# Masking six of a head's 32 units on ScalarE instead of VectorE

## The chip, the cores and the metric

The kernel runs on one core of a Trainium2 chip. The metric is the time of one execution on the device, in microseconds (us). The engines are TensorE (PE: matrix products; PEld is its loading of weights), VectorE (DVE), ScalarE (ACT), GpSimd (POOL) and SyncE (SP, which issues the DMAs). Each engine works through its own instruction queue in order; they meet through semaphores.

## The reference

A small vision transformer of one layer on 64 images, all in fp32. Each image gives 64 tokens (a Haar wavelet transform, resized and projected) and a class token, so 65 tokens of 64 channels. Then comes attention with a position bias (8 heads), and then a second block, in which the time goes: a product-key memory. It is, for each of 8 heads and each token,

```
sim = q_pk . pk_keys                  # 2 x 64 scores
scores, idx = top_k(sim, 16)          # on both sides
score = scores[0][:, None] + scores[1][None, :]      # 16 x 16 sums
final_scores = softmax(top_k(score, 16))
k = sum(final_scores * keys_table[index]);  v = sum(final_scores * values_table[index])
```

followed by a causal attention of the 65 tokens with these k and v, and a projection. A head's table has 4096 rows.

## The kernel before

**No gather.** The kernel forms the weight of every one of the 4096 rows of a head's table: exp(score of the row) where the row is among the best 16 and zero elsewhere, and multiplies the table with these weights. A token's scores are shifted beforehand so that the 16 best sums are at or above zero and the others below it. A weight is then exp(a) if a >= 0 and 0 if a < 0, with a = the sum of two shifted scores.

**Tiling.** The images go in ten passes of 5, 7, 7, 7, 7, 7, 7, 7, 5, 5 images, so a pass has 325 or 455 tokens. A pass has 8 heads, a head 32 units of 128 table rows: 80 heads and 2560 units in all. One unit g goes through four operations:

- `spread_scores(g)` (L652): TensorE writes the sums a of 128 rows and all tokens of the pass into one of NA = 3 buffers in PSUM.
- `exp_unit(g)` (L836): ScalarE writes exp(a) to one of RING = 4 buffers `wts` in SBUF.
- `mask_unit(g)` (L1019): VectorE multiplies that by (a >= 0), in place, and reads a from PSUM again.
- `add_rows(g)` (L664): TensorE adds table rows times weights to the head's result. This product in fp32 is two matmul instructions in the trace.

**Order.** All engines walk the same slots (`slots()`, L265), one per unit; a slot's unit within its head is called u below. In slot g TensorE issues `spread_scores(g + 2)`, then `add_rows(g - 1)`. The first reuses the buffer of unit g - 1, so both wait for the mask of unit g - 1. ScalarE and VectorE have unit g itself in slot g, ahead of what else the slot holds. That else is written out by hand:

- The next head's scores, in tiles of up to 128 tokens (3 or 4 tiles per head). A tile starts at u = 28, 0, 4 and 8; the steps follow at fixed distances (constants of L66): the best 16 on VectorE (`best16`, L983 to L987, at 2, 3 and 5), candidates on GpSimd (at 6), the best 24 of them on VectorE (`top24`, L996 to L1005, at 8 to 12), the shift on GpSimd (`threshold`, L417 to L427, at 13), the sum of exponentials on ScalarE (`partition_sum`, L811, at 14), a rounded copy there (L818, at 15) and the copy of the transposed scores (L826, at 19).
- The causal attention with the result of the previous head (`attend`: L1039 at u = 4, L1043 at 5, L1046 at 9, L1054 at 17 on VectorE; L842 at 7, L845 at 8, L848 at 14 on ScalarE).
- The next pass's first block (`front`): its layer norms, its projections and one attention head in every 17 slots (L930, L935, L942, L954 on VectorE; L782, L788 on ScalarE; L386, L392 on GpSimd).

Of the kernel before, what the change touches and what calls it, by code (L numbers as in the profile page):

```python
# [24 lines left out]
ACT = mybir.ActivationFunctionType  # L25
# [9 lines left out]
CH = NK * NK // 128  # L35
# [13 lines left out]
UNITS = HEADS * CH  # L49

NA, ACC, TK, AT, FR = 3, 3, 5, 6, 7
RING = 4
# [17 lines left out]
QK, VAL, NRM, ATT = LN1 + 11, LN1 + 14, LN1 + 17, LN1 + 28  # L70
PERIOD = 17

GROUPS = CH * H // 4
FOLD = ROWS


def tile_at(g, step):

    return TILE_START.get(g - step)
# [7 lines left out]
def turned(g):  # L87

    return sum(1 for start in TILE_START if start + TURN < g)


def task_at(p, q, step):
# [50 lines left out]
def build(nc, d):  # L143
    with ExitStack() as ctx:
        def sb(name, shape, dt=F32):
            return ctx.enter_context(nc.sbuf_tensor(name, shape, dt))

        def sem(name):
            return ctx.enter_context(nc.semaphore(name))
# [26 lines left out]

        a_ready, e_ready, w_ready, out_done, kv_ready = (
            sem("a_ready"), sem("e_ready"), sem("w_ready"), sem("out_done"), sem("kv_ready"))

        xh_ready, h_moved = sem("xh_ready"), sem("h_moved")  # L180
        s2_mm, s2_add, s2_red, s2_sub, s2_exp = sem("s2_mm"), sem("s2_add"), sem("s2_red"), sem("s2_sub"), sem("s2_exp")
# [32 lines left out]
        wts = sb("wts", [128, RING, TP])  # L214
# [35 lines left out]
        ps = ctx.enter_context(nc.psum_tensor("ps", [128, 8, 512], F32))  # L250
# [5 lines left out]
        def tokens(p):  # L256
            return PASSES[p] * L
# [7 lines left out]
        def slots():  # L265

            for g in range(-H * CH, UNITS + CH):
                k = g // CH
                yield g, k, g % CH, k // H + 1, g % (H * CH)
# [196 lines left out]
        def _(pe):  # L466
# [126 lines left out]
            def fold(q):  # L593

                g = (q - FOLD) // 2
                h, c = g // (CH // 4), 4 * (g % (CH // 4))
                if (q - FOLD) % 2 == 0 and 0 <= g < GROUPS:
                    pe.wait_ge(tables_in[h], 16 * 16)
# [6 lines left out]
                h = g // (CH // 4)  # L605
                if (q - FOLD) % 2 == 1 and 0 <= g < GROUPS:
                    pe.wait_ge(fold_copied, g + 1)
# [7 lines left out]
            def scores(g, k, t):  # L615
# [7 lines left out]
                if k == 0:  # L623
                    pe.wait_ge(fold_copied, GROUPS)
                if k % H == 2:
# [16 lines left out]
            def spread_scores(g):  # L642

                k, c = g // CH, g % CH
                if c == 0:
                    pe.wait_ge(st_ready, TILE_BASE[k + 1])
                if c == CH // 2:
                    pe.wait_ge(st_copied, 64 * (k + 1))
                if g >= NA:
                    pe.wait_ge(w_ready, g - NA + 1)  # L650
                t, q = tokens(k // H) + 1, c % QUADS
                mm(ps[0:128, g % NA, 0:t], spread[:, q * 128:(q + 1) * 128], st[:, k % 2, ORDER[c // QUADS], 0:t],  # L652
                   start=True, stop=True).then_inc(a_ready, 1)

            def add_rows(g):

                k, c = g // CH, g % CH
                pe.wait_ge(w_ready, g + 1)
                if g == 0:
                    pe.wait_ge(fold_out, GROUPS)  # L660
                if c == 0 and k >= 2:
                    pe.wait_ge(kv_ready, k - 1)
                t, i = tokens(k // H), QUADS * ORDER[c // QUADS] + c % QUADS
                mm(ps[0:128, ACC + k % 2, 0:t], table[:, k % H, i, :], wts[:, g % RING, 0:t],  # L664
                   start=(c == 0), stop=(c == CH - 1)).then_inc(out_done, 1)
# [54 lines left out]
        def _(act):  # L720
            A = nc.scalar.activation
# [72 lines left out]
            def fold(q):  # L794
                g = (q - FOLD - 1) // 2
                if (q - FOLD) % 2 == 1 and 0 <= g < GROUPS:
                    act.wait_ge(fold_turned, g + 1)
# [31 lines left out]
            def exp_unit(g):  # L829
                act.wait_ge(a_ready, g + 1)  # L830
                if g == 0:
                    act.wait_ge(fold_mm, GROUPS)
                if g >= RING:
                    act.wait_ge(out_done, g - RING + 1)
                t = tokens(g // (H * CH))
                A(wts[:, g % RING, 0:t], ps[0:128, g % NA, 0:t], ACT.Exp).then_inc(e_ready, 1)  # L836

            def attend(a, u):
                n = PASSES[a // H]
# [13 lines left out]
            for g, k, u, p, q in slots():  # L853
                if 0 <= g < UNITS:
                    exp_unit(g)
                if tile_at(g, OUT):
                    h, t = tile_at(g, OUT)
                    scores(TILE_BASE[h] + t, TILE[h // H])
                if tile_at(g, ZSUM):
                    h, t = tile_at(g, ZSUM)  # L860
                    partition_sum(TILE_BASE[h] + t, TILE[h // H])
                if tile_at(g, HIGH):
                    h, t = tile_at(g, HIGH)
# [11 lines left out]
        def _(dve):  # L875
# [87 lines left out]
            def fold(q):  # L963
                g = (q - FOLD - 4) // 2
                if (q - FOLD) % 2 == 0 and 0 <= g < GROUPS:
                    h, c = g // (CH // 4), 4 * (g % (CH // 4))
                    dve.wait_ge(fold_mm, g + 1)
                    V.tensor_copy(table[:, h, c:c + 4, :].rearrange("p c n -> p (c n)"), ps[0:128, ACC + g % 2, :])\
                        .then_inc(fold_out, 1)
# [19 lines left out]
            def top24(n, tt, step):  # L989

                if step == 0:
                    dve.wait_ge(cand_ready, n + 1)
                    if n >= SCR:
                        dve.wait_ge(st_mm, n - SCR + 1)

                    V.tensor_reduce(stat[0:tt, n % SCR, 0:1], best[0:tt, n % 2, :, :].rearrange("p s k -> p (s k)"),  # L996
                                    AX.X, ALU.max, apply_absolute_value=True)
                else:
                    dve.wait_ge(top_ready, 5 * n + step)
                i = step // 2  # L1000
                src = cand[0:tt, :] if step < 2 else cand_rest[0:tt, :]
                if step % 2 == 0:
                    V.max(top[0:tt, n % SCR, 8 * i:8 * i + 8], src).then_inc(top_ready, 1)  # L1003
                else:
                    V.match_replace(cand_rest[0:tt, :], top[0:tt, n % SCR, 8 * i:8 * i + 8], src, LOWEST)\  # L1005
                        .then_inc(top_ready, 1)

            def invert_sum(k, t):
                n, tt = TILE_BASE[k] + t, TILE[k // H]
                dve.wait_ge(z_ready, n + 1)  # L1010
                if k >= 2 and t == 0:
                    dve.wait_ge(rz_put, 16 * (k - 1))
                V.reciprocal(rz[0:tt, k % 2, t:t + 1], stat[0:tt, n % SCR, 2:3]).then_inc(rz_ready, 1)

            def mask_unit(g):

                dve.wait_ge(e_ready, g + 1)
                t = tokens(g // (H * CH))
                V.scalar_tensor_tensor(out=wts[:, g % RING, 0:t], in0=ps[0:128, g % NA, 0:t], scalar=0.0,  # L1019
                                       in1=wts[:, g % RING, 0:t], op0=ALU.is_ge, op1=ALU.mult).then_inc(w_ready, 1)  # L1020

            def take_sum(k):

                dve.wait_ge(out_done, CH * (k + 1))
                dve.wait_ge(rz_in, 16 * (k + 1))
                if k >= 1:
                    dve.wait_ge(v2_mm, k)
                t = tokens(k // H)
                V.tensor_tensor(kv[:, 0:t], ps[0:128, ACC + k % 2, 0:t], rz_row[:, k % 2, 0:t], ALU.mult)\
                    .then_inc(kv_ready, 1)  # L1030
# [24 lines left out]
                        .then_inc(ffn_added, 1)  # L1055

            for g, k, u, p, q in slots():
                if 0 <= g < UNITS:
                    mask_unit(g)
                if k >= 1 and u == 1:  # L1060
                    take_sum(k - 1)
                if tile_at(g, ZINV):
                    invert_sum(*tile_at(g, ZINV))
                for step in reversed(range(5)):
                    if tile_at(g, TOP + step):
                        h, t = tile_at(g, TOP + step)
                        top24(TILE_BASE[h] + t, TILE[h // H], step)
                for step in (1, 2, 3):
                    if tile_at(g, BEST[step - 1]):
                        h, t = tile_at(g, BEST[step - 1])  # L1070
                        best16(TILE_BASE[h] + t, TILE[h // H], step)
                if k >= 1:
                    attend(k - 1, u)
                if 0 <= k < HEADS and k % H == 0:
                    if u == 6:

                        if k >= 1:
                            dve.wait_ge(s2_mm, k)
                        V.tensor_copy(xh[0:C, 0:tokens(k // H)], xf[:, 0:tokens(k // H)]).then_inc(xh_ready, 1)
                    if u == 20:  # L1080

                        if k >= 1:
                            dve.wait_ge(y_mm, k // H)
                        V.tensor_copy(h_sb[:, 0:tokens(k // H)], hf[:, 0:tokens(k // H)]).then_inc(h_moved, 1)
                if p < len(PASSES):
                    front(p, q)
                if p == 0:
                    fold(q)
# [47 lines left out]
```

## Time and profile before

| | |
|---|---|
| time, median of 3 | 3224.49 us (3223.86 to 3225.56) |
| the profiled execution | 3226.79 us, its span 3225.0 us |
| PE busy | 3121.5 us (97%) |
| DVE busy | 2430.2 us (75%) |
| ACT busy | 1826.3 us (57%) |
| POOL busy | 1109.1 us (34%) |
| granted TensorE clock | 0.994 of full speed |

Busy time is the share of the span in which an engine executes; a busy PE is not a PE at its peak, since matmuls are pipelined and their ends modelled. Weight loads (PEld) are shorter than matmuls and run ahead of them, so a wait of TensorE shows best as idle time ahead of a weight load, put down to the one that ended it. "Issue" as a releaser is time in which the engine waited for nothing that the profile shows.

### The profile page before, as it was taken

How to read it: one execution, taken by the hardware profiler on the slowest of the kernel's cores; microseconds unless marked ns; L12 is line 12 of the kernel's file. 1: busy time of each engine (PE TensorE's matmuls, PEld its weight loads, DVE VectorE, ACT ScalarE, POOL GpSimd, SP SyncE). 2: the span in 40 equal slices, each digit the busy share in tenths (PEclk: the TensorE clock that was granted, in tenths of full speed). 3: DMA queues.
4: the chain of work that ended last, by engine and by line, in shares of the span. 5: the costliest groups of instructions: out<-in, count | busy, mean ns of one | idle time of the engine just before them, and what ended most of it. 6: DMA issues, size and time to landing. Idle time of an engine off the chain costs nothing.

```text
span 3225.0 us, 56578 instructions
## 1 busy us (share of the span) xinstructions
PE 3121.5 (97%) x16716; PEld 2030.7 (63%) x16716; DVE 2430.2 (75%) x8690; ACT 1826.3 (57%) x4759; POOL 1109.1 (34%) x2712
## 2 busy tenths in 40 slices
PE   7889999999999999999999999999999999999998
PEld 7856665665566556655665566556655665676666
DVE  3567777877787778777878787877777887677776
ACT  3455555555555555556555655565556555555555
POOL 1124333433343334333433243334333333333331
PEclk9999999999999999999999999999999999999999
DMA  9010110001000100010001100100010001010110
GB/s 217 20 25 17 17 32 15 16 16 33 10 19 19 24 19 18 19 24 19 18 19 23 20 18 19 23 20 19 18 22 20 18 19 21 18 25 17 26 25 18
DMA packets 91702, 80.85 MB, mean 25 GB/s; under 512 B 56001, under 2 KB 86916, under 8 KB 91396
## 3 DMA queue, kind: packets, MB, share of 16 engines
q1 hardware_dynamic: 91396, 77.23, 11.5%
q8 instruction: 136, 2.23, 0.3%
q14 instruction: 170, 1.39, 0.2%
HBM read 38.64 MB, written 1.20 MB: 12 GB/s over the span
## 4 chain that ended last, share of the span: by engine, by line
PE 76%; DVE 11%; ACT 5%; issue 4%; POOL 3%; DMA 0%; SPq 0%; ACTq 0%; POOLq 0%; DVEq 0%
PE ps L664 43%; PE ps L652 15%; DVE wts L1019 5%; ACT wts L836 2%; PE ps L611 2%; PE ps L628 2%; PE ps L562 2%; PE ps L677 2%; PE ps L637 1%; PE ps L693 1%; PE ps L580 1%; DVE top L1003 1%; ACT L836 1%; PE ps L602 1%; PE ps L682 1%
## 5 line engine op out<-in xcount | busy, mean ns | idle before, releaser
L664 PE MATMUL ps<-wts,table 128*128 128x455 f32 (+1 forms) x5120 | 2204.4, 513 | 0.0
L1019 DVE SCALAR_TENSOR_TENSOR wts<-ps,wts 128x455 f32<-128x455 f32 (+1 forms) x2560 | 1460.6, 580 | 596.7 <-ACT wts L836 581.2
L652 PE MATMUL ps<-st,spread 128*128 128x456 f32 (+1 forms) x2560 | 1354.7, 529 | 63.2 <-DVE wts L1019 58.8
L836 ACT ACTIVATE wts<-ps 128x455 f32<-128x455 f32 (+1 forms) x2560 | 1234.1, 514 | 212.6 <-PE ps L652 207.6
L664 PEld LDWEIGHTS ps<-wts,table 128*128 128x128 f32 x5120 | 942.9, 190 | 173.1 <-issue 96.9
L652 PEld LDWEIGHTS ps<-st,spread 128*128 128x128 f32 x2560 | 484.2, 189 | 519.7 <-DVE wts L1019 395.0
L401 POOL TENSOR_TENSOR cand<-best 114x64 f32<-114x64 f32 (+1 forms) x296 | 86.7, 293 | 1048.3 <-DVE best L987 1047.5
L811 ACT ACTIVATE cand_e<-top,stat 114x16 f32<-114x16 f32 (+1 forms) x296 | 91.1, 308 | 372.3 <-POOL stat L424 371.3
L807 ACT ACTIVATE sc<-ps 114x128 f32<-114x128 f32 (+1 forms) x296 | 82.2, 278 | 373.3 <-PE ps L628 373.1
L417 POOL TENSOR_SCALAR stat<-top 114x1 f32<-114x1 f32 (+1 forms) x296 | 79.4, 268 | 404.7 <-DVE top L1003 399.9
L826 ACT ACTIVATE st<-ps 128x228 fp32r<-128x228 f32 (+1 forms) x296 | 105.0, 355 | 142.2 <-PE ps L637 141.1
L433 POOL TENSOR_TENSOR parts<-sc,parts 114x128 f32<-114x128 f32 (+1 forms) x296 | 135.1, 456 | 137.3 <-ACT parts L818 136.4
L637 PEld LDWEIGHTS ps<-ident,parts 114*128 114x128 f32 (+1 forms) x592 | 83.8, 142 | 124.2 <-issue 96.3
L392 POOL TENSOR_TENSOR scratch<-scratch,red 65x455 f32<-65x455 f32 (+1 forms) x80 | 70.4, 880 | 235.7 <-DVE red L935 235.7
L427 POOL TENSOR_SCALAR sc<-sc,stat 114x64 f32<-114x64 f32 (+1 forms) x296 | 137.8, 466 | 29.2
L1003 DVE MAX8 top<-cand_rest 114x8 f32<-114x100 f32 (+1 forms) x592 | 147.5, 249 | 0.0
L628 PEld LDWEIGHTS ps<-w_sim,xh 128*114 128x114 f32 (+1 forms) x444 | 78.6, 177 | 76.4 <-issue 66.5
L421 POOL TENSOR_SCALAR stat<-stat,top 114x1 f32<-114x1 f32 (+1 forms) x296 | 111.3, 376 | 32.8
L985 DVE MATCH_REPLACE8 rest<-best,sc 114x64 f32<-114x64 f32 (+1 forms) x592 | 118.7, 207 | 0.0
L637 PE MATMUL ps<-ident,parts 114*128 114x114 f32 (+1 forms) x592 | 107.3, 262 | 10.9 <-POOL parts L433 10.9
L386 POOL TENSOR_SCALAR kx<-hx,head_of 64x455 f32<-64x455 f32 (+1 forms) x80 | 107.8, 1347 | 25.9 <-DVE hx L923 25.9
L983 DVE MAX8 best<-sc 114x8 f32<-114x64 f32 (+1 forms) x592 | 100.1, 210 | 3.1 <-ACT sc L807 3.1
(142 smaller groups left out, 3418.4 us busy)
## 6 DMA issues: line engine op xcount, KB each, us to landing
st<-st SPq DMA_DIRECT2D x320, 114.0 KB, 3.9
table<-in_table SPq DMA_DIRECT2D x128, 128.0 KB, 8.2
rz_row<-rz_dram SPq DMA_DIRECT2D x56, 228.0 KB, 4.4
rz_row<-rz_dram SPq DMA_DIRECT2D x24, 165.0 KB, 4.3
scratch<-in_x SPq DMA_DIRECT2D x7, 343.0 KB, 4.6
rz_dram<-rz SPq DMA_DIRECT2D x56, 1.8 KB
out<-s SPq DMA_DIRECT2D x7, 113.8 KB
scratch<-in_x SPq DMA_DIRECT2D x3, 245.0 KB, 3.0
```

Source lines behind the costliest of these rows:

```text
L386: P.tensor_scalar(kx[0:C, j % 2, 0:t], xf[:, 0:t], head_of[0:C, j:j + 1], None, ALU.mult)\
L421: P.tensor_scalar(sn[:, 0:1], sn[:, 0:1], sn[:, 1:2], tp[:, 0:1], ALU.min, ALU.add)\
L427: P.tensor_scalar(sc[0:tt, n % SCR, 0:NK], sc[0:tt, n % SCR, 0:NK], sn[:, 1:2], None, ALU.add)\
L433: P.tensor_tensor(parts[0:tt, n % 2, :, 1, :].rearrange("p (k s) m -> p k s m", s=2), sc[0:tt, n % SCR, :].rearrange("p (s k m) -> p k s m ...
L628: mm(ps[0:tt, TK, 0:128], src[:, t * tt:(t + 1) * tt], w_sim[:, k % H, :], start=True, stop=True).then_inc(sc_mm, 1)
L637: last = tr(ps[0:128, TK, x * tt:(x + 1) * tt], parts[0:tt, n % 2, 2 * x:2 * x + 2, :, :].rearrange("p k l m -> p (k l m)"), ident[0:tt, 0 ...
L652: mm(ps[0:128, g % NA, 0:t], spread[:, q * 128:(q + 1) * 128], st[:, k % 2, ORDER[c // QUADS], 0:t], start=True, stop=True).then_inc(a_rea ...
L664: mm(ps[0:128, ACC + k % 2, 0:t], table[:, k % H, i, :], wts[:, g % RING, 0:t], start=(c == 0), stop=(c == CH - 1)).then_inc(out_done, 1)
L836: A(wts[:, g % RING, 0:t], ps[0:128, g % NA, 0:t], ACT.Exp).then_inc(e_ready, 1)
L985: V.match_replace(rest[0:tt, side, :], top8, s, LOWEST).then_inc(best_ready, 1)
L1003: V.max(top[0:tt, n % SCR, 8 * i:8 * i + 8], src).then_inc(top_ready, 1)
L1019: V.scalar_tensor_tensor(out=wts[:, g % RING, 0:t], in0=ps[0:128, g % NA, 0:t], scalar=0.0, in1=wts[:, g % RING, 0:t], op0=ALU.is_ge, op1= ...
```

## The change

In units 3, 8, 13, 18, 23 and 28 of each head (480 of 2560 units) the mask isn't made by VectorE. ScalarE makes two passes instead of one: a leaky line (Prelu) that leaves a >= 0 as it is and multiplies a < 0 with 1e30, from PSUM to `wts`; then, after a wait for that to be written, the exponential in place, which makes zero of hugely negative numbers. `add_rows` of such a unit waits for the second pass (`cut_ready`), and the `spread_scores` that reuses its PSUM buffer waits for the first alone (`steep_ready`). VectorE skips the unit.

```
+ON_ACT = (3, 8, 13, 18, 23, 28)
+STEEP = 1.0e30
+def on_act(g):
+    return g % CH in ON_ACT
+def act_units(g):
+    return g // CH * len(ON_ACT) + sum(1 for c in ON_ACT if c < g % CH)
+def dve_units(g):
+    return g - act_units(g)
@@ TensorE, spread_scores
-                if g >= NA:
-                    pe.wait_ge(w_ready, g - NA + 1)
+                if g >= NA and on_act(g - NA):
+                    pe.wait_ge(steep_ready, act_units(g - NA + 1))
+                elif g >= NA:
+                    pe.wait_ge(w_ready, dve_units(g - NA + 1))
@@ TensorE, add_rows
-                pe.wait_ge(w_ready, g + 1)
+                if on_act(g):
+                    pe.wait_ge(cut_ready, act_units(g + 1))
+                else:
+                    pe.wait_ge(w_ready, dve_units(g + 1))
@@ ScalarE, exp_unit
-                A(wts[:, g % RING, 0:t], ps[0:128, g % NA, 0:t], ACT.Exp).then_inc(e_ready, 1)
+                if on_act(g):
+                    A(wts[:, g % RING, 0:t], ps[0:128, g % NA, 0:t], ACT.Prelu, alpha=STEEP).then_inc(steep_ready, 1)
+                    act.wait_ge(steep_ready, act_units(g + 1))
+                    A(wts[:, g % RING, 0:t], wts[:, g % RING, 0:t], ACT.Exp).then_inc(cut_ready, 1)
+                else:
+                    A(wts[:, g % RING, 0:t], ps[0:128, g % NA, 0:t], ACT.Exp).then_inc(e_ready, 1)
@@ VectorE
-                dve.wait_ge(e_ready, g + 1)
+                dve.wait_ge(e_ready, dve_units(g + 1))
...
-                if 0 <= g < UNITS:
+                if 0 <= g < UNITS and not on_act(g):
                     mask_unit(g)
```

## Rows read from the trace of the kernel before

**Rows 1.** The page: span, busy time of each engine.
```profile
span 3225.0 us, 56578 instructions
PE 3121.5 (97%) x16716; PEld 2030.7 (63%) x16716; DVE 2430.2 (75%) x8690; ACT 1826.3 (57%) x4759; POOL 1109.1 (34%) x2712
```

**Rows 2.** Waits of the whole run: waiter, releaser: us in total, times, longest us.
```profile
DVE wts L1019 <- ACT wts L836: 581.2, 701, 3.6
PEld ps L652 <- DVE wts L1019: 395.0, 821, 2.4
ACT cand_e L811 <- POOL stat L424: 371.3, 257, 3.0
```

**Rows 3.** Weight loads in order of time, head 34: start, us, what, [idle before, releaser].
```profile
1541.09 0.19 PEld L652 LDWEIGHTS ps<-st,spread 128*128 128x128 f32 x1 [0.71 <-DVE wts L1019]
1542.93 0.19 PEld L652 LDWEIGHTS ps<-st,spread 128*128 128x128 f32 x1
1543.63 0.19 PEld L652 LDWEIGHTS ps<-st,spread 128*128 128x128 f32 x1 [0.19 <-issue]
```

**Rows 4.** Engine shares from mask 2 to mask 14, eight heads: PE, PEld, DVE, ACT, POOL.
```profile
1423.79:1438.30 14.51, 14.51 (x68) 8.47 (x67) 13.98 (x62) 7.74 (x19) 6.38 (x17) 1.00 0.16 42
...
sum 128.94, PE 126.56 PEld 76.44 DVE 116.98 ACT 73.55 POOL 53.60; mean PE 15.82 PEld 9.56 DVE 14.62 ACT 9.19 POOL 6.70
```

**Rows 5.** The same view, from mask 23 to the next head's first spread, eight heads.
```profile
sum 63.58, PE 63.06 PEld 39.20 DVE 37.41 ACT 36.01 POOL 10.46; mean PE 7.88 PEld 4.90 DVE 4.68 ACT 4.50 POOL 1.31
```

**Rows 6.** Waits of weight loads, head 33, spreads 5 to 15 (1466.92 to 1484.59).
```profile
PEld ps L652 <- DVE wts L1019: 3.6, 5, 1.1
```

**Rows 7.** The same of head 34 (1512.52 to 1527.94).
```profile
PEld ps L652 <- DVE wts L1019: 1.8, 4, 0.7
```

**Rows 8.** The same of head 35 (1553.98 to 1568.67).
```profile
PEld ps L652 <- DVE wts L1019: 1.1, 4, 0.3
```

**Rows 9.** Groups by shape: count, busy us, mean ns, idle before.
```profile
L1019 DVE SCALAR_TENSOR_TENSOR wts<-ps,wts 128x455 f32<-128x455 f32 x1792 | 1094.3, 619 | 435.2 <-ACT wts L836 425.2
L836 ACT ACTIVATE wts<-ps 128x455 f32<-128x455 f32 x1792 | 924.4, 545 | 143.1 <-PE ps L652 138.9
L1019 DVE SCALAR_TENSOR_TENSOR wts<-ps,wts 128x325 f32<-128x325 f32 x768 | 366.3, 488 | 161.5 <-ACT wts L836 156.0
L845 ACT ACTIVATE s<-s 65x455 f32<-65x455 f32 x56 | 32.4, 578 | 0.0
L845 ACT ACTIVATE s<-s 65x325 f32<-65x325 f32 x24 | 11.3, 472 | 0.3 <-POOL s L443 0.3
L836 ACT ACT_TABLE_LOAD x27 | 34.6, 1283 | 0.5
```

**Rows 10.** VectorE in order of time, head 34, units 3 and 4.
```profile
1513.16 0.62 DVE L1019 SCALAR_TENSOR_TENSOR wts<-ps,wts 128x455 f32<-128x455 f32 x1
1513.70 0.08 DVE L985 MATCH_VALUE_LOAD rest<-best,sc 114x8 f32 x1
```

**Rows 11.** ScalarE in order of time, head 34, around units 15, 19 and 23.
```profile
1528.53 0.31 ACT L811 ACTIVATE cand_e<-top,stat 114x16 f32<-114x16 f32 x1 [2.79 <-POOL stat L424]
1533.92 0.31 ACT L811 ACTIVATE cand_e<-top,stat 114x16 f32<-114x16 f32 x1 [2.34 <-POOL stat L424]
1539.10 0.31 ACT L811 ACTIVATE cand_e<-top,stat 114x16 f32<-114x16 f32 x1 [2.08 <-POOL stat L424]
1539.84 0.53 ACT L836 ACTIVATE wts<-ps 128x455 f32<-128x455 f32 x1
1540.27 0.30 ACT L818 ACTIVATE parts<-sc 114x128 fp32r<-114x128 f32 x1
1540.47 0.35 ACT L826 ACTIVATE st<-ps 128x228 fp32r<-128x228 f32 x1
1540.71 1.44 ACT L836 ACTIVATE wts<-ps 128x455 f32<-128x455 f32 x3
```

**Rows 12.** VectorE there: masks of units 23, then 24.
```profile
1540.40 0.63 DVE L1019 SCALAR_TENSOR_TENSOR wts<-ps,wts 128x455 f32<-128x455 f32 x1 [1.84 <-ACT wts L836]
1541.28 0.63 DVE L1019 SCALAR_TENSOR_TENSOR wts<-ps,wts 128x455 f32<-128x455 f32 x1 [0.25 <-ACT wts L836]
```

More of the change, by code:

```diff
@@ L178, in build @@
             sem("a_ready"), sem("e_ready"), sem("w_ready"), sem("out_done"), sem("kv_ready"))
+        steep_ready, cut_ready = sem("steep_ready"), sem("cut_ready")
         xh_ready, h_moved = sem("xh_ready"), sem("h_moved")
```

## The prediction

> **What bounds the kernel now.** The page first: TensorE is busy 97% of the span, VectorE 75%, ScalarE 57% [rows 1]. TensorE's work isn't changed, so all that can be won is time in which TensorE stands. The table of waits says how much, and for whom: ahead of the weight load of L652 TensorE's loader stood 395.0 us in 821 places until a mask of L1019 was done [rows 2]. Not all of it is a loss. Where nothing is late, the loader still stands 0.19 us before that load, until the matmuls ahead have taken their weights [rows 3]. So the stall is 395.0 - 821 x 0.19 = 239 us, some 3.0 us in each of 80 heads. This is the ceiling of the change: 3225.0 - 239 = 2986.
>
> Then where in a head it lies. I went through all 80 heads, unit by unit, with the weight loads in order of time. The pattern of a pass repeats from pass to pass within 0.02 us, so eight heads (32 to 39) stand for the passes of seven images. Between mask 2 and mask 14 VectorE is busy 117.0 of 128.9 us, that is 91%, while ScalarE is busy 73.6 [rows 4]; here VectorE is the bound and TensorE follows. Nearly half of the stall is here: the spreads 5 to 15, which need the masks 2 to 12. By head it differs: 3.6 us of waits in 5 places at head 33, thus 2.65 of stall [rows 6]; 1.8 in 4, thus 1.0 [rows 7]; 1.1 in 4, thus 0.3 [rows 8]. My count by head over 32 to 39, with these three: 1.35, 2.65, 1.03, 0.32, 0.71, 1.71, 1.55, 1.35, mean 1.3; in heads of five images 1.66.
>
> From unit 15 on it is another thing. VectorE has time there (37.4 of 63.6 us after mask 23 [rows 5]), and the stall comes by ScalarE: L811 stands for GpSimd's threshold, 2.79, 2.34 and 2.08 us in one head, 371.3 us in all [rows 2, 11], and the exponentials behind it in the queue come late. The third of these waits ends at 1539.10; exponential 23 starts at 1539.84, its mask waits 1.84 us for it and TensorE stands 0.71 for the mask [rows 3, 11, 12]. The loop is exponential 19, masks 19 and 20 with the last step of a tile's `top24`, four short GpSimd operations, L811, exponential 23, and it takes 1539.10 - 1533.92 = 5.18 us for four slots. What starts the first loop of a head is the end of `top24` at u = 12, on the loaded VectorE.
>
> **The change part by part.**
>
> *Off VectorE:* 6 masks a head, 336 of 455 tokens at 619 ns and 144 of 325 at 488 ns [rows 9], 208 + 70 = 278 us. Starts of neighbours overlap, so a mask holds the queue for 0.54 us (1513.16 to 1513.70 [rows 10]), and by the ratio of the rows some 0.42 with five images.
>
> *Onto ScalarE:* the first pass takes the place of the exponential. Prelu is in no row; the nearest is the exponential from PSUM of the same shape, 545 ns [rows 9], and I take that. It could differ by the width of the rows for one shape, 0.53 to 0.58, which gives 480 x 0.03 = 15 us of a busy time with idle time beside it, nothing in the sum. The second pass is an exponential from SBUF: L845 has 578 and 472 ns for 455 and 325 tokens [rows 9], 336 x 0.578 + 144 x 0.472 = 262 us. The new wait between the two is for the engine's own write. Three exponentials in a row take 1.44 us [rows 11], so starts are 0.45 apart, and with the wait the second starts 0.55 to 0.65 after the first. A bound below is none at all (0.45), a bound above 0.15 more, as much again as a hop from ScalarE to VectorE and back. So a unit holds ScalarE some 0.6 us longer: 2.1 us in the sum of 1826 + 262 = 2088 us, 65% of the span. Behind the waiting instruction stands the next unit's exponential or a copy of L807, L818, L826, and behind those VectorE's masks, GpSimd's L433 and TensorE's transposes.
>
> *Latency of such a unit:* before, 0.53 and 0.63 in a row [rows 11, 12], 1.2 us with the hop; after, 0.55 + 0.6, the same. But a mask that stood in VectorE's backlog now doesn't: unit 18 is done 0.65 after its first pass instead of 2.3 us (my mean over the passes of seven).
>
> *TensorE's wait is split:* the spread needs only the first pass, so it goes some 0.6 us earlier than the product. In head 34 spread 26 goes at 1540.45 or soon after, instead of 1541.09, and the product of unit 23 at about 1541.0 instead of 1541.19 [rows 3, 11].
>
> Now unit by unit. **Units 3 and 8** lie in the stretch that VectorE bounds, ahead of masks 5 to 12 and of the end of `top24` at u = 12. They take 2 x 0.54 = 1.08 us out of a queue that is full. ScalarE has idle time there to take 2 x 0.6: 73.6 busy of 128.9, so 6.9 us a head idle [rows 4]. TensorE can win no more than its stall in the head. So the eight heads win 1.08, 1.08, 1.03, 0.32, 0.71, 1.08, 1.08, 1.08, mean 0.93; 56 heads x 0.93 = 52 us, and 24 heads x 0.84 = 20. Sum 72 us. **Unit 13** comes after the last step at u = 12 and before a place where VectorE waits for exponential 15; its 0.54 turns into idle time. **Unit 18** stands ahead of a wait of ScalarE of about 2.1 us for GpSimd and of one of VectorE for exponential 19: free on ScalarE, worth nothing on VectorE. **Unit 23** is between L811 and L818, L826 and exponential 24, where ScalarE has no gap at all from 1539.10 to 1542.15 [rows 11]. Exponential 24 moves 0.6 later, to 1541.3, and mask 24 with it; the mask waited for it before (0.25 [rows 12]). Spread 27, which needs mask 24, went at 1542.93 after other work without waiting [rows 3], so in this head it costs nothing; in heads where nothing lies between, it costs up to 0.5. Against this stands the 0.2 to 0.5 that the split wait gives at spread 26. I take zero for both; the ends are +0.4 and -0.4 a head, 32 us either way. **Unit 28:** VectorE waits there anyway; ScalarE is behind by 0.6 for two slots, and the slack of mask 29 was 0.96 on average. Zero.
>
> The loop of 5.18 us holds no removed mask (19 and 20 stay). The head of it starts 1.08 earlier, but TensorE has by then become 0.93 faster itself, so the stalls behind unit 15 stay as they were.
>
> Against the profiled execution: 3225.0 - 72 = 3153 for the span, 1.8 more around it (3226.79 - 3225.0) is 3155, and the median of the runs lies 2.3 below the profiled one: **3152 us**. Its own range is 3125 to 3180.
>
> **Of the Trainium skill** two rules speak against this. The trace shows for the mask 619 ns and for a pass of ScalarE over as much from SBUF 578 [rows 9]. "ScalarE: Activation LUTs", section on rules for kernel authors, sends work of the kind of relu and multiply to VectorE as the faster engine per element; by that the trade would lose. In fp32, as the rows stand, it doesn't: the two are within 7%. And the table load, which the trace has 27 times at 1283 ns on this line [rows 9]: the same page (Table sets) makes every set change a load, and lists relu and copy as in every set but doesn't name Prelu. What that would make is the last rival.
>
> **The rivals.**
>
> *Better: the relief carries through the chain.* If `top24` at u = 12 and again at 16 and 20 ends earlier by more than TensorE gains (13 and 18 freed as well), GpSimd and L811 come earlier and the stalls of masks 15 to 25 go too. They are the other 1.7 us a head. If 0.65 of it goes (the 1.08 of one more pair of masks, less what units 23 to 28 don't get): 72 + 80 x 0.65 = 124, so 3100 (3075 to 3125). For it: 4 of 6 units lie behind the loaded stretch, and GpSimd in places starts right when `top24` ends. Against: rows 12's 1.84 us, in which VectorE stood idle.
>
> *Little: paid back in the stretch.* ScalarE's exponentials 4 and 9 come 0.6 later, VectorE waits for them and of 1.08 only a third is left: 24 us, so 3200 (3180 to 3218).
>
> *Slower: ScalarE's queue.* The place is the exponential behind an added pass (4, 9, 14, 19, 24, 29). Each is 0.6 later; where its mask was already tight, TensorE stands for it. The price is 0.6 a place and head, 48 us for each of the six places. With two of them in full (24 and 9) and 72 won only by a half, 96 - 36 = +60, so 3285; it decides from the point at which more than 1.5 of the six places are tight (1.5 x 48 = 72). For it: 315 of the 632 stalls above 0.06 us that I counted have a mask behind a late exponential. Against: 13 and 18 have slack from waits of ScalarE behind them. Range 3231 to 3300.
>
> *Slower by far: table loads.* If Prelu needs other tables, 480 units have two loads of 1.283 us [rows 9]: 1232 us on ScalarE, 1826 + 262 + 1232 = 3320 busy, more than the span, and with its waits in order of 3900. Against: Copy (L818, L826) stands between exponentials without a load [rows 11].
>
> **How the numbers follow.** Forecast 0.44, better 0.25, little 0.14, within 0.2% 0.05, slower 0.09, table loads 0.03. A difference of 0.2% (6.4 us) is about what a measurement of this kernel can tell. Faster: 0.44 + 0.25 + 0.14 = 0.83; same 0.05; slower 0.12. The range leaves out the slower cases (0.12), most of no change and the last of the better one: 3080 to 3212.
>
> **What would show it.** In the table of waits the loader's wait for masks falls from 395 by some 72 us and more, as each place that is no longer counted takes its 0.19 along, with a new entry for ScalarE's passes at L652 and L664. VectorE's busy time falls to some 2170, ScalarE's rises to some 2090, with 480 Prelu of 0.55 us and as many table loads as before. Between masks 2 and 14 the windows shorten by 0.9 us a head; from 15 on they keep their length, and VectorE's wait for exponentials there grows. The forecast is wrong if the stretch behind unit 15 shortens too (the better rival), or if L652 waits long for masks 24 and 9 behind late exponentials (the slower one).

## The result and the profile after

The changed kernel takes 3245.89 us (median of 4 runs, 3243.05 to 3246.54) against 3224.61 us (4 runs): a ratio of 1.0064, 95% interval 1.0049 to 1.0079. It is 21 us slower. The forecast was 3152 us, 72 us faster, so the sign is wrong.

The page of the changed kernel:

```profile
span 3241.3 us, 56578 instructions
PE 3126.8 (96%) x16716; PEld 2025.7 (62%) x16716; DVE 2200.4 (68%) x8210; ACT 2059.3 (64%) x5239; POOL 1105.5 (34%) x2712
```

The work moved as planned. VectorE is 230 us less busy than before and ScalarE 233 us more [rows 1]; the prediction had some 260 for both (2170 and 2090 us busy), having added up whole durations where neighbours overlap. The groups by shape (count, busy us, mean ns, idle before) show both passes; L862 is the Prelu, L864 the exponential in place, L866 the exponential of the other units:

```profile
L866 ACT ACTIVATE wts<-ps 128x455 f32<-128x455 f32 x1456 | 752.1, 543 | 83.0 <-PE ps L673 80.6
L864 ACT ACTIVATE wts<-wts 128x455 f32<-128x455 f32 x336 | 195.9, 583 | 10.5
L862 ACT ACTIVATE wts<-ps 128x455 f32<-128x455 f32 x336 | 182.3, 543 | 29.1 <-PE ps L673 28.2
L866 ACT ACT_TABLE_LOAD x18 | 23.1, 1283 | 0.3
L864 ACT ACT_TABLE_LOAD x9 | 11.5, 1283 | 0.2
```

Prelu costs what the exponential costs, 543 ns, the second pass 583 ns (578 forecast), and the table loads of the unit's line are 18 + 9 = 27, as before [rows 9]. So the prices of the parts held. The table of waits (waiter, releaser: us, times, longest us) shows where the relief went:

```profile
DVE wts L1049 <- ACT wts L866: 799.4, 666, 4.1
PEld ps L673 <- DVE wts L1049: 402.5, 759, 2.6
...
ACT cand_e L835 <- POOL stat L443: 282.7, 226, 2.9
```

VectorE now waits 799 us for exponentials instead of 581, so nearly all of the 230 us it was relieved of turned into waiting [rows 2]. TensorE's loader stands 402.5 us in 759 places, and by the prediction's count that is 402.5 - 759 x 0.19 = 258 us of stall, where it was 239.

**The loss has two places.** I compared the two traces slot by slot. The slot of a spread is here the time from its weight load at L652 (now L673) to that of the next spread; it is averaged over heads by position in the head. First come the passes of seven images, heads 8 to 63, then those of five (22 heads of 24, without the first and the last):

```
us per head       spreads 0 to 9   10 to 16   17 to 24   25 to 28   29 to 31
seven images          -0.03          +0.16      +0.01      +0.23      +0.02
five images            0.00          -0.10      -0.15      +0.01      +0.01
```

Up to spread 9 every slot has its length of before within 0.03 us: the relief by unit 3 does nothing. Spread 12 waits for mask 9 and spread 27 for mask 24, so the first loss comes behind unit 8, the second behind unit 23. In passes of five images the change is a small gain, 0.23 us a head, and neither place a loss. Together 56 x 0.39 - 24 x 0.23 = 16 us, which is the difference of the two spans (3241.3 - 3225.0).

The averages hide that heads differ. By position (heads 32 to 39 and their like in the other passes of seven), the slots behind unit 8, unit 13 and unit 23:

```
us per head      32     33     34     35     36     37     38     39
spreads 10-14  +0.55  -0.32  +0.13  +0.56  +0.18  +0.05  +0.01  +0.56
spreads 15-17  -0.01   0.00  -0.02  -0.02   0.00   0.00  -0.34  -0.02
spreads 25-28   0.00  +0.43  -0.23  +0.23  +0.42  +0.01  +0.52  +0.44
```

Head 35 shows both places.

*Unit 8.* ScalarE before, in order of time (start, duration, what). Unit 8 is the exponential at 1561.02, unit 9 that at 1561.92:

```profile
1560.57 0.55 ACT L788 ACTIVATE scratch<-ps 65x455 f32<-65x455 f32 x1
1561.02 0.54 ACT L836 ACTIVATE wts<-ps 128x455 f32<-128x455 f32 x1
1561.45 0.58 ACT L845 ACTIVATE s<-s 65x455 f32<-65x455 f32 x1
1561.92 0.54 ACT L836 ACTIVATE wts<-ps 128x455 f32<-128x455 f32 x1
```

And after (from spread 1 to spread 12 of this head every weight load of a spread is 6.35 us later in this trace, so 1568.89 answers to 1562.54 of before):

```profile
1566.92 0.55 ACT L812 ACTIVATE scratch<-ps 65x455 f32<-65x455 f32 x1
1567.37 0.54 ACT L862 ACTIVATE wts<-ps 128x455 f32<-128x455 f32 x1
1567.93 0.58 ACT L864 ACTIVATE wts<-wts 128x455 f32<-128x455 f32 x1
1568.42 0.56 ACT L875 ACTIVATE s<-s 65x455 f32<-65x455 f32 x1
1568.89 0.53 ACT L866 ACTIVATE wts<-ps 128x455 f32<-128x455 f32 x1
```

ScalarE has no gap in either list. Exponential 9 starts 1.52 us after the first pass of unit 8, where it was 0.90 after exponential 8: 0.62 us later, about the length of the added pass. VectorE after, with mask 9:

```profile
1567.71 0.25 DVE L1033 MAX8 top<-cand 114x8 f32<-114x100 f32 x1
1569.46 0.63 DVE L1049 SCALAR_TENSOR_TENSOR wts<-ps,wts 128x455 f32<-128x455 f32 x1 [1.50 <-ACT wts L866]
```

It is done with everything early and stands 1.50 us for that exponential. Before, mask 9 followed VectorE's other work without a wait, at 1562.56; now it is at 1569.46, which is 1563.11 on the old scale, 0.55 later. Nor could it have come much earlier in this head: exponential 9 of before ended at 1561.92 + 0.54 = 1562.46, 0.10 ahead of its mask. The masks 10 to 12 hang on it one after the other, and TensorE's loads behind them stand. After, spreads 13 to 15:

```profile
1571.69 0.19 PEld L673 LDWEIGHTS ps<-st,spread 128*128 128x128 f32 x1 [0.51 <-DVE wts L1049]
...
1572.84 0.19 PEld L673 LDWEIGHTS ps<-st,spread 128*128 128x128 f32 x1 [0.64 <-DVE wts L1049]
...
1574.00 0.19 PEld L673 LDWEIGHTS ps<-st,spread 128*128 128x128 f32 x1 [0.66 <-DVE wts L1049]
```

The same three before:

```profile
1565.03 0.19 PEld L652 LDWEIGHTS ps<-st,spread 128*128 128x128 f32 x1 [0.19 <-issue]
...
1566.00 0.19 PEld L652 LDWEIGHTS ps<-st,spread 128*128 128x128 f32 x1 [0.19 <-DVE wts L1019]
...
1567.08 0.19 PEld L652 LDWEIGHTS ps<-st,spread 128*128 128x128 f32 x1 [0.31 <-DVE wts L1019]
```

*Unit 23.* ScalarE after, from the end of its wait for GpSimd to exponential 24 at 1588.13:

```profile
1586.34 0.31 ACT L835 ACTIVATE cand_e<-top,stat 114x16 f32<-114x16 f32 x1 [1.23 <-POOL stat L443]
...
1586.64 0.53 ACT L862 ACTIVATE wts<-ps 128x455 f32<-128x455 f32 x1
1587.20 0.58 ACT L864 ACTIVATE wts<-wts 128x455 f32<-128x455 f32 x1
1587.69 0.29 ACT L842 ACTIVATE parts<-sc 114x128 fp32r<-114x128 f32 x1
1587.89 0.34 ACT L850 ACTIVATE st<-ps 128x228 fp32r<-128x228 f32 x1
1588.13 0.54 ACT L866 ACTIVATE wts<-ps 128x455 f32<-128x455 f32 x1
```

Again a full queue. From exponential 23 to exponential 24 it was 0.87 us before (1579.76 to 1580.63), and from Prelu 23 to exponential 24 it is 1.49 now. Mask 24 then stands 2.19 us for it, and TensorE 0.66 ahead of spread 27:

```profile
1588.70 0.63 DVE L1049 SCALAR_TENSOR_TENSOR wts<-ps,wts 128x455 f32<-128x455 f32 x1 [2.19 <-ACT wts L866]
```

```profile
1589.39 0.19 PEld L673 LDWEIGHTS ps<-st,spread 128*128 128x128 f32 x1 [0.66 <-DVE wts L1049]
```

Before, spread 27 went with the 0.19 us that it has where nothing is late.

**Why not at the other four.** Two averages over the passes of seven: by how much the exponential behind the added pass starts later than before (counted from the weight load of the spread before its own), and how long, before, its mask started after its end.

```
behind unit                        3      8     13     18     23     28
exponential later, us            0.51   0.55   0.19   0.02   0.43   0.51
mask after exponential, us       0.98   0.33   1.06   0.28   0.06   0.11
```

Behind 3 and 13 the mask has on average more slack than the exponential is late, and behind 18 the exponential isn't late, as ScalarE waits there for GpSimd anyway. Behind 28 mask 29 does come 0.41 us late, but no slot of TensorE is longer for it.

### The profile page after: what moved, and what is told of

Its sections match the earlier page's. It is cut to its first block, busy times and chain, and to the rows that moved or that the text cites. A ratio compares the mean times of both kernels' runs of the same rounds, so it can differ in the third digit from the quotient of the medians.

```text
span 3241.3 us, 56578 instructions
## 1 busy us (share of the span) xinstructions
PE 3126.8 (96%) x16716; PEld 2025.7 (62%) x16716; DVE 2200.4 (68%) x8210; ACT 2059.3 (64%) x5239; POOL 1105.5 (34%) x2712
## 4 chain that ended last, share of the span: by engine, by line
PE 76%; DVE 8%; ACT 7%; issue 4%; POOL 3%; SPq 0%; DMA 0%; ACTq 0%; POOLq 0%; DVEq 0%
PE ps L688 42%; PE ps L673 15%; DVE wts L1049 4%; ACT wts L866 3%; PE ps L701 2%; PE ps L630 2%; PE ps L647 2%; PE ps L581 2%; PE ps L717 2%; PE ps L599 1%; PE ps L656 1%; PE ps L706 1%; PE ps L590 1%; PE ps L621 1%; ACT wts L862 1%
## 5 line engine op out<-in xcount | busy, mean ns | idle before, releaser
L1049 DVE SCALAR_TENSOR_TENSOR wts<-ps,wts 128x455 f32<-128x455 f32 (+1 forms) x2080 | 1188.3, 580 | 810.8 <-ACT wts L866 799.4
L673 PE MATMUL ps<-st,spread 128*128 128x456 f32 (+1 forms) x2560 | 1347.8, 527 | 73.2 <-DVE wts L1049 69.1
L866 ACT ACTIVATE wts<-ps 128x455 f32<-128x455 f32 (+1 forms) x2080 | 1002.6, 511 | 114.9 <-PE ps L673 111.3
L673 PEld LDWEIGHTS ps<-st,spread 128*128 128x128 f32 x2560 | 483.2, 189 | 539.6 <-DVE wts L1049 402.5
L862 ACT ACTIVATE wts<-ps 128x455 f32<-128x455 f32 (+1 forms) x480 | 245.6, 512 | 49.5 <-PE ps L673 48.4
L864 ACT ACTIVATE wts<-wts 128x455 f32<-128x455 f32 (+1 forms) x480 | 264.4, 551 | 15.1
L436 POOL TENSOR_SCALAR stat<-top 114x1 f32<-114x1 f32 (+1 forms) x296 | 78.6, 265 | 341.2 <-DVE top L1033 336.8
```

The costliest lines, as they stand in the source:

```text
L862: A(wts[:, g % RING, 0:t], ps[0:128, g % NA, 0:t], ACT.Prelu, alpha=STEEP).then_inc(steep_ready, 1)
L864: A(wts[:, g % RING, 0:t], wts[:, g % RING, 0:t], ACT.Exp).then_inc(cut_ready, 1)
```

## The experiments

Theory A: the loss lies at units 8 and 23 alone, since the exponential behind them has no slack; the other four cost and give nothing. Theory B: each added pass costs alike. Each kernel was timed together with the kernel before, in three groups (medians of the kernel before: 3224.86, 3225.34 and 3225.06 us). Edits are against the changed kernel.

**Unit 23 alone.**

```
-ON_ACT = (3, 8, 13, 18, 23, 28)
+ON_ACT = (23,)
```

> Of the six units only 23 goes to ScalarE. Theory A (two places): the loss sits at two units whose following exponential has no slack, 8 and 23; the slot lengths of the two traces give unit 23 +0.25 us a head of seven images and -0.09 with five, 56 x 0.25 - 24 x 0.09 = +12, so 3236 us. Theory B (each added pass costs the same): 21 us / 6 = +3.5, so 3228 us.

Measured: 3238.57 us, ratio 1.0043 (1.0031 to 1.0056), +13.7 us. This is what theory A expected (3236); theory B (3228) is out. In its trace only spreads 25 and 26 of the passes of seven differ by more than 0.03 us: -0.25 in the slot of 25, as spread 26 reuses the PSUM buffer of unit 23 after the first pass alone, then +0.50 in that of 26, as spread 27 waits for mask 24 behind the late exponential 24. Of the 0.50, 0.25 is the lead given back.

**The four other units.**

```
-ON_ACT = (3, 8, 13, 18, 23, 28)
+ON_ACT = (3, 13, 18, 28)
```

> Units 8 and 23 go back to VectorE, the other four stay on ScalarE. Theory A: these four cost and give nothing, 3224 us within 3. Theory B: 4 x 3.5 = +14, so 3238 us. The prediction's own account (unit 3 worth 0.54 us a head in a full VectorE queue) would have 3185 us.

Measured: 3222.84 us, ratio 0.9995 (0.9986 to 1.0003), no change. 320 masks less on VectorE and 320 passes more on ScalarE together come to nothing at these places; what the slots show is a gain of 0.34 us behind unit 13 in one of the eight kinds of head, that of head 38, and of some 0.05 in heads of five images, some 3 us in all and less than the runs can tell.

**VectorE's relief without ScalarE's load.** The masks of the six units are left out altogether.

```
-                    pe.wait_ge(steep_ready, act_units(g - NA + 1))
+                    pe.wait_ge(cut_ready, act_units(g - NA + 1))
...
-                    A(wts[:, g % RING, 0:t], ps[0:128, g % NA, 0:t], ACT.Prelu, alpha=STEEP).then_inc(steep_ready, 1)
-                    act.wait_ge(steep_ready, act_units(g + 1))
-                    A(wts[:, g % RING, 0:t], wts[:, g % RING, 0:t], ACT.Exp).then_inc(cut_ready, 1)
+                    A(wts[:, g % RING, 0:t], ps[0:128, g % NA, 0:t], ACT.Exp).then_inc(cut_ready, 1)
```

> All six units get one exponential on ScalarE and no mask anywhere (the mask of these units is left out), so VectorE is relieved and ScalarE gets nothing more. Theory A: VectorE's queue starts afresh at mask 9, which waits for exponential 9, so the relief at 3, 8, 13, 18, 28 is worth little; what is left is that unit 23 is ready 0.6 us sooner (stall of 0.28 us at spread 26): 3200 us, at least 3185. If the prediction's relief was real and only the added passes ate it: 3150 us or less.

Measured: 3197.86 us, ratio 0.9915 (0.9902 to 0.9929), -27 us. Even with nothing to pay, the six places yield 27 us, not the 72 forecast. In the stretch behind units 3 and 8 (slots of spreads 10 to 14) it is 0.17 us a head of seven images and 0.33 of five, where the prediction had 0.93 and 0.84. VectorE's wait for exponentials grows here too:

```profile
DVE wts L1047 <- ACT wts L864: 730.3, 659, 4.0
PEld ps L673 <- DVE wts L1047: 342.6, 738, 2.5
```

**ScalarE's load without VectorE's relief.** Both passes, and the mask on VectorE besides, with the waits of the kernel before.

```
-                    A(wts[:, g % RING, 0:t], wts[:, g % RING, 0:t], ACT.Exp).then_inc(cut_ready, 1)
+                    A(wts[:, g % RING, 0:t], wts[:, g % RING, 0:t], ACT.Exp).then_inc(e_ready, 1)
...
-                if 0 <= g < UNITS and not on_act(g):
+                if 0 <= g < UNITS:
```

> All six units get both passes on ScalarE and the mask on VectorE as well, as before; so ScalarE's load alone. Theory A: exponentials 9 and 24 come 0.6 us later as in the changed kernel, and unit 23 itself is another 0.6 later: 3224 + 17 + 56 x 0.5 + something at unit 8, some 3265 us. If lateness on ScalarE is not the cause of the loss: 3224 to 3230 us.

Measured: 3287.86 us, ratio 1.0196 (1.0182 to 1.0210), +63 us (+41 expected). Load on ScalarE costs, but most of it not as in the changed kernel: of the 61 us of all slots, 18 are in that of spread 10, 22 in that of 25 and 6 in that of 30, which end with the spreads that wait for the masks of units 8, 23 and 28 themselves. In the changed kernel those three masks don't exist. So the two halves don't add up to the whole (-27 + 63 = +36, not +21), and 63 us is not the price of the passes in the changed kernel.

**Unit 8 alone.** `ON_ACT = (8,)`.

> Of the six units only 8 goes to ScalarE. Exponential 9 comes some 0.6 us later and mask 9, at which VectorE's full queue begins, with it. The slot lengths from spread 10 to 16 of the changed kernel give +0.17 us a head of seven images and -0.16 with five: 56 x 0.17 - 24 x 0.16 = +6, so 3231 us. If unit 8's loss was caused together with others: 3225 us.

Measured: 3232.60 us, ratio 1.0024 (1.0014 to 1.0035), +7.3 us. With +13.7 for unit 23 and -2.0 for the other four this makes +19.0 of the +21.3: the two places account for the result within the intervals. The slots say the same: with unit 8 alone those of spreads 10 to 14 change by 0.22 us a head of seven images and with unit 23 alone those of 25 to 28 by 0.23, both as in the changed kernel.

If theory A holds, better places can be told from the trace: where ScalarE waits *behind* the unit, so that the added pass is hidden, and where the mask lies *ahead* of something late.

**Units 12, 16 and 20, and one slot later.** `ON_ACT = (12, 16, 20)` and `ON_ACT = (13, 17, 21)`.

> The three units 12, 16 and 20 go to ScalarE. Their masks lie between a late exponential (15, 19) and the end of top24, from which GpSimd's threshold and ScalarE's next exponentials hang, and ScalarE waits for GpSimd behind each of them, so the added pass is hidden. Theory A: each of the three loops shortens by up to 0.54 us; the stalls at spreads 18, 22 to 24 and 26 to 28 (1.27 us a head of seven, 1.56 of five) mostly go: 3224 - 56 x 0.9 - 24 x 1.1 = 3148 us, from 3130 to 3170. If relief of VectorE is of no use behind unit 12 either: 3222 to 3230.

> The same number of masks moved, one slot later: behind the end of top24 at u = 12, 16 and 20, so outside the loop. Theory A: VectorE's relief turns into idle time ahead of the late exponential: within 5 us of 3224. If the place within the loop does not matter: the same as with 12, 16 and 20.

Measured: 3205.26 us, ratio 0.9938 (0.9926 to 0.9951), for the first, 3218.85 us, ratio 0.9981 (0.9972 to 0.9990), for the second. The place matters (20 us against 6.5, where at most 5 were expected), but the gain is a quarter of the 77 us expected. In head 34, where the loop ahead of exponential 23 had L811 wait 2.08 us [rows 11], the wait is shorter by more than half with 12, 16 and 20:

```profile
1526.92 0.31 ACT L835 ACTIVATE cand_e<-top,stat 114x16 f32<-114x16 f32 x1 [0.95 <-POOL stat L443]
```

The loop ahead of exponential 15 is not, in this head: GpSimd takes up the threshold (L436) only when it is through with two operations for other work, as it did before (L433 at 1526.41, then L417 at 1526.95).

```profile
1513.37 1.45 POOL L405 TENSOR_SCALAR kx<-hx,head_of 64x455 f32<-64x455 f32 x1
1514.79 0.45 POOL L452 TENSOR_TENSOR parts<-sc,parts 114x128 f32<-114x128 f32 x1
1515.33 0.26 POOL L436 TENSOR_SCALAR stat<-top 114x1 f32<-114x1 f32 x1
...
1516.58 0.29 POOL L443 TENSOR_SCALAR stat<-stat,top 114x1 f32<-114x1 f32 x1
```

ScalarE stands 2.77 us for it there (2.79 before [rows 11]), so `top24` done earlier buys nothing. But head 34 and its like in other passes are the exception. In heads 32, 33 and 35 to 39 GpSimd starts this threshold 0.44 to 0.54 us earlier than before (counted from spread 10), and over the passes of seven exponential 23 starts 0.83 us earlier on average. The loops do shorten, and yet a head ends only 0.25 us sooner. A part is given back by the exponentials behind the three units: 13, 17 and 21 start 0.40, 0.41 and 0.42 us later. The slot of spread 23 grew by 0.24 us (0.41 with five images), while those of 22, 24 and 25 shrank by 0.17, 0.11 and 0.14; of the 0.24, 0.17 is only the lead of spread 23. What keeps the rest of the 0.83 from TensorE isn't shown.

**Unit 10 besides.** `ON_ACT = (10, 12, 16, 20)`.

> As with 12, 16 and 20, and unit 10 besides, whose mask lies in VectorE's full queue of masks 9 to 14, with ScalarE waiting for GpSimd behind exponential 10. Theory A: the stalls at spreads 13 to 15 (0.82 us a head of seven, 0.86 of five) go by half: 30 us less than with three units, some 3118 us. Rival: exponential 11 comes 0.6 us later, which costs as much as it gives: the same as with three units.

Measured: 3193.31 us, ratio 0.9900 (0.9887 to 0.9914), 12 us better than with three, 30 expected. Mask 10 is in the stretch where VectorE really goes from mask to mask, and the stall ahead of spread 13 (0.42 us a head) is gone. Against the kernel with three, the slot of spread 12 is 0.44 us shorter, 13 is 0.22 longer, 15 is 0.10 longer and 17 is 0.10 shorter in passes of seven; in passes of five it is 0.68 shorter and 0.44 longer, and the whole head gains nothing. So half and more comes back in the next slot, as the next mask is the late one, and the 12 us are those of the passes of seven (56 x 0.22).

**Unit 16 alone.** `ON_ACT = (16,)`.

> Of 12, 16 and 20 only 16 goes to ScalarE. With the three, exponential 19 came no earlier in heads 33 to 35 of seven images, and GpSimd was at work for other lines until it took up the threshold; with five images spread 21 shortened by 0.28 us and spread 22 by 0.15. If that is unit 16's: 24 x 0.43 = 10 us less and nothing in passes of seven, 3214 us. If it is a joint work of the three: 3222 or more.

Measured: 3219.64 us, ratio 0.9984 (0.9975 to 0.9992), -5.4 us. As supposed, only passes of five images change: spread 21 is 0.27 us shorter, spread 22 is 0.10 longer and not shorter, so half of the 10 us.

**Five units.** `ON_ACT = (7, 10, 12, 16, 20)` and `ON_ACT = (7, 10, 12, 16, 21)`.

> The four units of the run before and unit 7: ScalarE waits 1.7 us for TensorE behind exponential 7 on average, so the added pass is hidden, and mask 7 (stall of 0.14 us at spread 10, of 0.13 with five images) is tight in a third of the heads. Theory A: 0.13 x 80 = 10 us less than with four, 3183 us. Rival: VectorE waits for exponential 8 or 9 anyway: 3193 us.

> Unit 21 in place of 20: behind 20 exponential 21 came 0.6 us later and the slot of spread 23 grew by 0.24 us (0.41 with five images), behind 21 ScalarE waits for GpSimd. But mask 20 is back in the loop ahead of the end of top24. Theory A has both of about the same size: 3183 us within 6. If the loop is the larger: 3190 us or more.

Measured: 3189.28 us, ratio 0.9890 (0.9875 to 0.9905), and 3190.67 us, ratio 0.9894 (0.9880 to 0.9907). Unit 7 brings 4 us of the 10 expected, and 20 or 21 makes a difference of only 1.4 us. With (7, 10, 12, 16, 20) the change is 1.1% faster than the kernel before, and the fastest of all; 400 masks moved instead of 480. Its waits beside those of the changed kernel:

```profile
DVE wts L1049 <- ACT wts L866: 688.4, 735, 3.4
PEld ps L673 <- DVE wts L1049: 259.1, 542, 2.4
ACT cand_e L835 <- POOL stat L443: 149.2, 173, 2.9
```

By the count of the prediction, 259.1 - 542 x 0.19 = 156 us of stall are left of 239. That is 83 us less, and the span is 38 us shorter (3187.3). Most of the difference is a fault of the count: where a spread follows a unit of ScalarE, its load no longer waits for VectorE, and its 0.19 us and any stall are put down to something else. The idle time ahead of the loads of the two products, whatever ended it, fell from 519.7 + 173.1 to 444.4 + 202.1 us, so by 46. The other 37 of the 83 only changed their name.

## Why the prediction was wrong

**The ceiling** of 239 us stands: relief alone reached 27 of it, the best kernel 36.

**The prices of the parts** were right: 543 and 583 ns, no table load, second pass 0.56 us after the first (1567.37 to 1567.93), 0.55 to 0.65 forecast. The early spread 26 came too: in head 34, 0.5 us earlier against the spread before it.

**The step that failed is "They take 2 x 0.54 = 1.08 us out of a queue that is full".** It rests on VectorE being 91% busy from mask 2 to mask 14 [rows 4], and it priced units 3 and 8 at 0.93 us a head. With nothing to pay for they are worth 0.17 (heads of seven images), and in the changed kernel the slots of spreads 10 to 14 lose 0.22. The average of 91% hides that the queue empties within the stretch, and the trace that the prediction used has it. VectorE before, head 34, masks 6, 8 and 10:

```profile
1517.30 0.63 DVE L1019 SCALAR_TENSOR_TENSOR wts<-ps,wts 128x455 f32<-128x455 f32 x1 [0.17 <-ACT wts L836]
...
1519.84 0.63 DVE L1019 SCALAR_TENSOR_TENSOR wts<-ps,wts 128x455 f32<-128x455 f32 x1 [0.34 <-ACT wts L836]
...
1522.82 0.63 DVE L1019 SCALAR_TENSOR_TENSOR wts<-ps,wts 128x455 f32<-128x455 f32 x1 [0.26 <-ACT wts L836]
```

At each of these masks VectorE starts afresh, at the time that ScalarE sets. What is saved ahead of it is lost there. Head 34 has more such places than most; but each of the heads 32 to 39 has at least one, at mask 6 or mask 8, after an idle time of 0.14 to 2.69 us. In the changed kernel mask 6 of this head has an idle time of 0.49 us in place of 0.17 and starts at the same time after the head's start, 10.39 us against 10.40:

```profile
1523.83 0.63 DVE L1049 SCALAR_TENSOR_TENSOR wts<-ps,wts 128x455 f32<-128x455 f32 x1 [0.49 <-ACT wts L866]
```

So unit 3's part of the 72 us was nothing, as the run with 3, 13, 18 and 28 confirms. Unit 8's relief comes behind that restart or at it. In two of the eight heads (33 and 37, the two with the most stall in the prediction's count) it is real, 0.54 and 0.56 us where nothing is paid for it; in the other six it is 0.00 to 0.12 us. The trace of before has the reason. Relief ahead of mask 9 can't exceed the time between the end of exponential 9 and the start of its mask, 0.10 us in head 35 (lists above):

```
us per head                     32     33     34     35     36     37     38     39
mask 9 after exponential 9    0.10   0.98   0.22   0.10   0.52   0.63   0.03   0.10
won with nothing to pay       0.07   0.54   0.00   0.05   0.12   0.56   0.00   0.05
```

Only heads 33 and 37 have room for the whole 0.54. In head 34 VectorE starts afresh again at mask 10; what stops head 36 wasn't traced.

**"ScalarE has idle time there to take 2 x 0.6"** failed in the same way. The stretch has 55 us of idle time in 129 [rows 4], but not between units 8 and 9, where head 35 has four passes end to end. Instead of 36 us won by unit 8, the kernel with unit 8 alone is 7 us slower.

**Unit 23, taken as zero,** costs 0.23 us a head of seven images and 0.02 of five in the kernel that has it alone, 56 x 0.23 + 24 x 0.02 = 13 us (13.7 measured), within the +0.4 that was its upper end. Head 34, on which I based the zero, is the favourable one: other work of TensorE lies ahead of spread 27 [rows 3]. Head 35 has none there.

**Units 13, 18 and 28** were called worth nothing. For 18 and 28 that holds; unit 13 gives the 0.34 us in heads like 38, which the eight heads averaged together hid here too.

**The rival that came true** is the slower one, by ScalarE's queue. Its mechanism and its two places, exponentials 9 and 24, were named. Its chance was 0.09, and its range (3231 to 3300) holds the measured time. Its size was 60 us against 21: a late exponential doesn't cost its whole 0.6 us a head, since at unit 23 the spread ahead of it goes earlier (-0.25) and since heads differ in slack (at unit 23 from -0.23 to +0.52), and the relief that it set against this was mostly not there either. Its point of decision (1.5 places in full) was too high for the same reason: with next to no relief, the first tight place makes the kernel slower.

## What to carry to other kernels

A high busy share over a stretch doesn't make an engine its bound. Look for the instructions in it that start after an idle time: each resets the queue, and relief counts only between the last reset and the wait that it should shorten. Load moved to another engine is free only where that engine waits directly behind it, or where what hangs on the next instruction has slack. Both can be read instruction by instruction ahead of the change, and in more than one repetition of the pattern: here eight heads differ in which slots are tight, and a zero taken from head 34 alone was wrong.

## What the runs showed of the hardware

Prelu with an alpha of 1e30 takes the same time as the exponential on the same shape, 543 ns on 128x455 from PSUM and 440 (exponential 436) on 128x325, and it followed other functions without a table load of its own: the 27 loads on the lines of the units are at exponentials. An ACTIVATE on 128x455 that waits for the one before it on its own engine starts 0.56 to 0.59 us after it, where neighbours without such a wait are 0.43 to 0.45 apart, so the wait costs some 0.1 us.
